# Dividing by the softmax's sum behind the value product, for the first five sequences of a fused attention and feed-forward kernel

### What does this kernel compute?

```python
def reference(x, ctx_512, g_xattn, g_ffn, q_norm_w, k_norm_w, w_out, W0, bias0, W1, bias1):
    x = x + tanh(g_xattn[0]) * attention(layernorm(x), ctx_512, ctx_512)
    x = x + tanh(g_ffn[0]) * ffn(layernorm(x))

def attention(q, k, v):
    q, k = rope(rms_norm(q, q_norm_w)), rope(rms_norm(k, k_norm_w))   # 16 heads and 4 groups of 32
    scores = einsum('bgnqd,bgkd->bgnqk', q, k) / sqrt(32)
    attn = softmax(where(causal, scores, -1e30), axis=-1)
    return einsum('bgnqk,bgkd->bgnqd', attn, v) @ w_out.T

def ffn(x):
    D = dot(float32(float16(x)), W0.T) + bias0                        # 512 -> 2048
    D = float16(gelu(D, approximate=False))
    return float16(dot(float32(D), W1.T) + bias1)                     # 2048 -> 512
```

### What does the change do?

For the first five sequences the exponentials are transposed without being divided. TensorE multiplies them with a block of ones (`add_exponentials`), which gives each sum in the place of every output element it divides; VectorE takes the reciprocal of that 128x512 tile from PSUM (`invert_sums`) and multiplies the value product by it in two halves (`scale_mixed`). ScalarE's exponentials then keep no sum. The first eight chunks of W0 are split by GpSimd, both parts, which also adds up the rope products from the third sequence on. The transposes of an early sequence take three banks in turn (the fourth group the first bank again), all ahead of the next scores, and the fillers in the loop go; ten stand ahead of it. The loads of the next inputs go ahead of the stores of W0's split. The sums need their own bank (`ps_ffn[1]`, `ps_proj` for the fifth).

```diff
-W0_CASTS = {-1: range(0, 2), 0: range(2, 5), 1: range(5, 6), 2: range(6, 7), 3: range(7, 8)}
-W0_SUBS = {0: range(0, 5), 5: range(5, 8)}
+W0_SPLITS = {0: (0, 1), 1: (2, 3), 2: (4, 5), 3: (6,), 4: (7,)}
...
+        ps_early = (ps_ffn[0], ps_ffn[1], ps_mixed, ps_ffn[0])
...
+        def sums_bank(s):
+            return ps_ffn[1] if s < EARLY - 1 else ps_proj
...
-            for f in range(5):
-                store_w0(f)
             for f in range(12, FC):
                 load_w0(f)
-            for f in range(5, SPLIT_EARLY):
-                load(f + 1)
+            for s in range(6, X_RING):
+                load(s)
+            for f in range(SPLIT_EARLY):
                 store_w0(f)
-            load(9)
...
+            def split_w0(f):
+                pool.wait_ge(w0_raw_landed[f], 16)
+                nc.gpsimd.tensor_copy(w_split[:, f, 0:D], w_raw[:, f, D:2 * D]).then_inc(w0_hi_early, 1)
+                pool.wait_ge(w0_hi_early, f + 1)
+                nc.gpsimd.tensor_tensor(w_split[:, f, D:2 * D], w_raw[:, f, D:2 * D],
+                                        w_split[:, f, 0:D].bitcast(FP32), ALU.subtract).then_inc(w0_split_early, 1)
...
-                if s > EARLY:
+                if s > 1:
                     pool.wait_ge(rope_products, 3 * s)
                     nc.gpsimd.tensor_tensor(qk_cos[:, :], qk_cos[:, :], qk_sin[:, :], ALU.add).then_inc(roped, 1)
...
-                    if h // PER_GROUP in sums_apart(s):
+                    if s < EARLY or h // PER_GROUP in sums_apart(s):
                         nc.scalar.activation(row, row, ACT.Exp, bias=minus_max[:, h:h + 1], scale=-1.0)\
                             .then_inc(exped, 1)
...
+            def invert_sums(s):
+                dve.wait_ge(sums_made, s + 1)
+
+                after(dve, mixed_copied, s)
+                nc.vector.reciprocal(inv_early[:, :], sums_bank(s)[:, :]).then_inc(sums_inverted, 1)
+
+            def scale_mixed(s):
+                dve.wait_ge(sums_inverted, s + 1)
+                dve.wait_ge(values_applied, s + 1)
+
+                after(dve, projected, s)
+                for half, made in ((0, mixed_begun), (1, mixed_copied)):
+                    cols = slice(half * D // 2, (half + 1) * D // 2)
+                    nc.vector.tensor_tensor(mixed_t[:, cols], ps_mixed[:, cols], inv_early[:, cols], ALU.mult)\
+                        .then_inc(made, 1)
...
+            normalise(1)
             for s in range(EARLY):
-                normalise(s + 1)
-                mask_and_max(s, (0, 1))
+                mask_and_max(s, (0,))
                 if s:
-                    copy_mixed(s - 1)
+                    invert_sums(s - 1)
+                mask_and_max(s, (1,))
+                if s:
+                    scale_mixed(s - 1)
                 mask_and_max(s, (2, 3))
-                invert(s, 0)
-                add_rope(s + 1)
-                if s < TILES:
-                    moments(s + 2)
+                if s == 0:
+                    add_rope(s + 1)
+                moments(s + 2)
                 if s >= 2:
                     normalise_x2(s - 2)
                 if s:
                     add_residual(s - 1)
+                    x2_statistics(s - 1)
+                normalise(s + 2)
...
+            def add_exponentials(s):
+
+                for g in range(GROUPS):
+                    pe.wait_ge(probs_copied[g], s + 1)
+                if s == 0:
+                    pe.wait_ge(ones_made, 1)
+                if sums_bank(s) is ps_proj:
+                    pe.wait_ge(residual_added, s)
+                for g in range(GROUPS):
+                    last = nc.tensor.matmul(sums_bank(s)[g * HD:(g + 1) * HD, :], ones[:, :], probs_t[:, g, :],
+                                            start=True, stop=True)
+                last.then_inc(sums_made, 1)
...
             scores(0)
             pe.wait_ge(rope_made, 1)
+            keep_busy(ps_ffn[0], 10)
             for s in range(EARLY):
                 if s:
+                    add_exponentials(s - 1)
                     apply_values(s - 1)
+                    if s >= 3:
+                        transpose_x(s - 3, s)
                     project(s - 1)
                 transpose_qk(s + 1)
-                transpose_probs(s, (0, 1))
+                transpose_probs(s, range(GROUPS))
                 scores(s + 1)
-                transpose_probs(s, (2, 3))
-                if s >= 2:
-                    transpose_x(s - 2, s)
+            transpose_x(TILES - 2, TILES)
+            add_exponentials(TILES)
             transpose_x(TILES - 1, TILES)
+            apply_values(TILES)
```

More of the change, by code:

```diff
@@ L85, in scaled_before @@
 def scaled_before(s):
-    return GROUPS * s - (2 if s > TILES else 0)
+    return GROUPS * (s - EARLY)
 def sums_apart(s):
@@ L129, in build @@
         ident16 = sb("ident16", [P, P], FP16)
+        ones = sb("ones", [P, HD])
+        inv_early = sb("inv_early", [P, D])
         w_out = sb("w_out", [P, PER_GROUP, D])
@@ L169, in build @@
         ps_ffn = banks[6:]
-        ps_x = [bank[:, :].bitcast(FP16)[:, 0:D].rearrange("p (k t) -> p k t", k=KC) for bank in (ps_mixed, ps_proj)]
+        ps_early = (ps_ffn[0], ps_ffn[1], ps_mixed, ps_ffn[0])
+        ps_x = [bank[:, :].bitcast(FP16)[:, 0:D].rearrange("p (k t) -> p k t", k=KC)
+                for bank in (ps_mixed, ps_proj, *ps_ffn)]
         x_landed = [sem(f"x_landed{r}") for r in range(X_RING)]
@@ L183, in build @@
         warm_made = sem("warm_made")
+        ones_made = sem("ones_made")
         const_zeroed = sem("const_zeroed")
@@ L206, in build @@
         scaled = sem("scaled")
-        scaled_by_dve = sem("scaled_by_dve")
+        sums_made = sem("sums_made")
+        sums_inverted = sem("sums_inverted")
+        mixed_begun = sem("mixed_begun")
         probs_transposed = sem("probs_transposed")
@@ L220, in build @@
         x_copied = sem("x_copied")
+        w0_hi_early = sem("w0_hi_early")
+        w0_split_early = sem("w0_split_early")
         w0_hi_done = sem("w0_hi_done")
@@ L232, in x_bank, with wait_split @@
         def x_bank(j):
-            return ps_x[j % 2 if j >= TILES else 1 if j < TILES - 1 else 0]
+            return ps_x[j % 2 if j >= TILES else 3 if j == TILES - 2 else 2]
+        def sums_bank(s):
+            return ps_ffn[1] if s < EARLY - 1 else ps_proj
+        def wait_split(eng, f):
+            if f < SPLIT_EARLY:
+                eng.wait_ge(w0_split_early, f + 1)
+            else:
+                eng.wait_ge(w0_split, f - SPLIT_EARLY + 1)
         def probs_of(s):
@@ L253, in store_w0 @@
             def store_w0(f):
-                sp.wait_ge(w0_split, f + 1)
+                wait_split(sp, f)
                 sp.dma_start(w0_split_out[f, :, :], w_split[:, f, :].bitcast(FP32)).then_inc(w0_stored[f], 16)
@@ L358, in scale_probs @@
             def scale_probs(s, g):
-                pool.wait_ge(inverted, 2 * s + g // 2 + 1)
+                pool.wait_ge(inverted, 2 * (s - EARLY) + g // 2 + 1)
                 rows = probs_of(s)[:, g * D:(g + 1) * D].rearrange("p (n k) -> p n k", k=P)
@@ L372, in _ @@
             nc.gpsimd.memset(mixed_t[:, :], 0.0).then_inc(warm_made, 1)
+            nc.gpsimd.memset(ones[:, :], 1.0).then_inc(ones_made, 1)
             pool.wait_ge(const_zeroed, 3)
@@ L387, in _ @@
             inverse_root(1)
-            for s in range(SEQS + 1):
+            for s in range(EARLY):
+                rope(s + 1)
+                for f in W0_SPLITS[s][:1] if s < TILES else ():
+                    split_w0(f)
+                inverse_root(s + 2)
+                for f in W0_SPLITS[s][1:]:
+                    split_w0(f)
+                if s:
+                    x2_inverse_root(s - 1)
+            for f in W0_SPLITS[TILES]:
+                split_w0(f)
+            for s in range(EARLY, SEQS + 1):
                 if s + 1 < SEQS:
@@ L396, in _ @@
                     scale_probs(s, 1)
-                if s == TILES:
-                    x2_inverse_root(s - 1)
                 if s + 2 < SEQS:
                     inverse_root(s + 2)
-                if s > TILES and s % TILES == 0:
+                if s % TILES == 0:
                     x2_inverse_root(s - 1)
-                if s < SEQS and s != TILES:
+                if s < SEQS:
                     scale_probs(s, 2)
@@ L423, in copy_probs @@
             def copy_probs(s, g):
-                bank = ps_ffn[g % 2] if s < EARLY else ps_scores[g]
+                bank = ps_early[g] if s < EARLY else ps_scores[g]
                 act.wait_ge(probs_transposed, GROUPS * s + g + 1)
                 after(act, values_applied, s)
+                if s <= EARLY:
+                    after(act, sums_made, s)
                 nc.scalar.activation(probs_t[:, g, :], bank[:, :], ACT.Copy).then_inc(probs_copied[g], 1)
@@ L478, in _ @@
             load_table(ACT.Exp, 0)
-            for f in W0_CASTS[-1]:
-                cast_w0(f)
             copy_queries(0)
```

(72 more changed lines are left out.)

### Where does the old version spend its time?

How to read it: one execution, slowest core, us unless ns; L and a number is a source line. 1 busy time by engine, 2 the same in 40 slices (tenths; PEclk the granted TensorE clock), 3 DMA queues, 4 the chain that set the end, 5 groups by cost and what they waited for, 6 DMA issues and landing times.

```text
span 421.0 us, 7026 instructions
## 1 busy us (share of the span) xinstructions
PE 396.5 (94%) x2244; PEld 283.9 (67%) x2244; DVE 256.0 (61%) x959; ACT 215.6 (51%) x665; POOL 171.4 (41%) x178
## 2 busy tenths in 40 slices
PE   8389998999959999999999999999999999999995
PEld 3355556575745777768586777768686767888884
DVE  5898888998898475483947274583845232322121
ACT  2788887968535153574957162675856101333000
POOL 4668883734949345180817254170803100000000
PEclk9799999999997999999999999999999999999999
DMA  6994000499710120437380110246370000683001
GB/s 175 336 370 148 2 3 0 145 366 414 271 50 2 37 77 25 129 129 232 112 269 22 56 59 26 76 144 218 132 255 2 25 26 25 225 292 108 26 25 50
DMA packets 28212, 53.51 MB, mean 127 GB/s; under 512 B 3088, under 2 KB 13456, under 8 KB 28048
## 3 DMA queue, kind: packets, MB, share of 16 engines
q1 hardware_dynamic: 27456, 52.97, 37.3%
q10 hardware_dynamic: 720, 0.10, 0.1%
HBM read 40.48 MB, written 12.58 MB: 126 GB/s over the span
## 4 chain that ended last, share of the span: by engine, by line
PE 65%; ACT 11%; DVE 9%; POOL 8%; issue 5%; DMA 2%; SPq 0%; POOLq 0%; DVEq 0%; ACTq 0%
PE bank L912 29%; PE bank L895 21%; PE bank L858 6%; ACT probs L438 4%; PE bank L812 4%; ACT L468 2%; POOL probs_odd L361 2%; ACT probs L435 2%; PE bank L846 2%; PE bank L830 2%; DVE w_split L641 2%; DMA ctx_ring<-in_ctx 2%; POOL probs L361 2%; DVE probs L564 1%; ACT hidden L464 1%
## 5 line engine op out<-in xcount | busy, mean ns | idle before, releaser
L912 PE MATMUL bank<-w_split,hidden 128*128 128x512 f32 x512 | 130.1, 407 | 0.0
L912 PEld LDWEIGHTS bank<-w_split,hidden 128*128 128x128 f32 x512 | 95.2, 190 | 29.5 <-issue 8.7
L895 PE MATMUL bank<-x_t,w_ring 128*128 128x512 f32 x384 | 93.2, 398 | 0.3
L895 PEld LDWEIGHTS bank<-x_t,w_ring 128*128 128x128 f32 x384 | 71.1, 188 | 21.6 <-issue 5.3
L438 ACT ACTIVATE probs<-probs,minus_max 128x128 f32<-128x128 f32 x176 | 67.9, 388 | 21.0 <-DVE minus_max L564 21.0
L464 ACT ACTIVATE hidden<-bank,bias 128x512 f16<-128x512 f32 x64 | 43.9, 686 | 63.3 <-PE bank L895 58.5
L361 POOL TENSOR_TENSOR probs<-probs,inv_sum 128x512 f32<-128x512 f32 x54 | 61.5, 1159 | 29.8 <-DVE inv_sum L587 29.8
L858 PE MATMUL bank<-w_out,mixed_t 128*128 128x512 f32 x128 | 58.5, 599 | 4.3 <-DVE mixed_t L610 4.2
L656 DVE CAST hidden<-hidden 128x512 fp32r<-128x512 f16 x64 | 32.6, 516 | 49.0 <-ACT hidden L464 49.0
L349 POOL TENSOR_TENSOR qk_cos<-qk_normed,rope_cos 128x640 f32<-128x640 f32 x15 | 23.3, 1556 | 93.5 <-DVE qk_normed L553 93.5
L564 DVE CUSTOM_DVE_ANT_0 probs<-bank,causal 128x128 f32<-128x128 f32 x224 | 49.2, 285 | 9.5 <-PE bank L830 9.5
(11 more groups left out here) (74 smaller groups left out, 459.4 us busy)
## 6 DMA issues: line engine op xcount, KB each, us to landing
w_ring<-w_split_out SPq DMA_DIRECT2D x48, 512.0 KB, 4.2
w_raw<-in_w_t SPq DMA_DIRECT2D x32, 256.0 KB, 6.5
w_split_out<-w_split SPq DMA_DIRECT2D x16, 512.0 KB, 7.5
x_ring<-in_x SPq DMA_DIRECT2D x16, 256.0 KB, 3.4
out<-x_ring SPq DMA_DIRECT2D x16, 256.0 KB, 2.0
ctx_ring<-in_ctx SPq DMA_DIRECT2D x16, 64.0 KB, 3.4
w_out<-in_w_out_t SPq DMA_DIRECT2D x1, 1024.0 KB, 8.3
norm_w<-in_q_norm_w SPq DMA_DIRECT2D x1, 256.0 KB, 3.4
```

Source lines behind the costliest of these rows:

```text
L895: last = nc.tensor.matmul(ps_ffn[f % 2][:, :], halves[:, cols], x_t[:, k, :], start=(k == 0 and half == 0), stop=(k == KC - 1 and half == 1))
L912: last = nc.tensor.matmul(ps_ffn[t % 2][:, :], hidden[:, f, t * P:(t + 1) * P], w_split[:, f, half * D:(half + 1) * D], start=(f == 0 and ...
```

### How fast was the old version?

| | |
|---|---|
| median of 3 runs | 423.58 us (421.5 to 423.93) |
| profiled execution | 422.77 us, its span 421.0 us |
| busy: TensorE | 396.5 us (94%) |
| busy: VectorE | 256.0 us (61%) |
| busy: ScalarE | 215.6 us (51%) |
| busy: GpSimd | 171.4 us (41%) |
| granted TensorE clock, mean | 0.984 |

### What did the forecast say?

The early sequences' loop through all engines, lengthened by a 3.3 us reciprocal, was taken to decide: four periods of 13.3 against 11.45 us cost 7.4, less 3.4 gained, perhaps 1 more in the sixth sequence; 428.5 us, range 419.5 to 433.

### Faster or slower?

The kernel now needs 2.7% more time.

The changed kernel takes 434.39 us (median of 4 runs, 432.49 to 436.28) against 423.55 us before (4 runs); the ratio is 1.0266, with a 95% interval of 1.0197 to 1.0335. It is 10.8 us slower: the interval lies above 1, but its lower end, 1.0197, leaves open whether the loss is over 2%. The profiled execution has a span of 434.3 us against 421.0, and a mean granted TensorE clock of 0.969 against 0.984.

The account below looks back on a forecast made before the run.

Parts of the forecast that it names:

- the ring: First five sequences: a loop of waits through all engines, starting one output projection every 11.45 us before the change.
- a period of 13.3 us: Early sequences, end of one batch of scores to the next: about 13.3 us with the reciprocal's 3.3, against 11.45 before.
- the term of 3.7 us for the projection: Early sequences on TensorE: the output projection counted at 3.7 us within the summed period of about 13.3 us.
- the 3.4 us gained once: Second sequence's masks on VectorE: start at about 23.2 us instead of 26.57, without five W0 subtractions; 3.4 us gained.
- four whole periods: Early sequences: four periods of about 13.3 us instead of 11.45, costing 7.4 us.
- the sum had 4: Early sequences: 7.4 us lost over four periods, less 3.4 us gained once, leaves 4 us.
- the busiest partner: Early sequences: GpSimd, scaling exponentials and making rope products, called TensorE's busiest partner; the change removes 4 scalings per sequence.
- the prediction had 5: Whole change: 4 us lost in the early periods, and perhaps 1 us more as the sixth sequence's masks wait for a reciprocal.
- The other side: Reciprocal at a column per cycle, 0.7 us: period about 10.8 us, kernel near 418; faster by over 1% had chance 0.12.
- The rival: Early sequences: added matmuls, missing fillers and GpSimd's W0 work lengthen the loop; with copies the kernel takes 421 to 434 us.

### Why was the prediction right in its direction and wrong in its size?

**The main cause.** The changed kernel, 10.8 us slower, is slower because of five reciprocals of 128x512 on VectorE, 3.36 us each, which TensorE has to wait for ahead of each early projection. With plain copies of 0.69 us in their place (the division left out), and every other part of the change kept, the kernel took 410.7 us, 12.3 us less than before. So the rest of the change gains 12.3 us and the reciprocals cost 23.7. About 13 of these are the waiting itself: the five holes ahead of the projections add up to 16.9 us in the changed kernel and 4.1 with copies, 12.8 us, and 5 times 3.36 - 0.69 is 13.3. About 11 are TensorE's clock: each hole of 2.4 to 3.95 us is followed by a projection of 5.3 to 6.75 us instead of 3.6 to 3.7, its granted clock 0.53 to 0.68, toward the lower of the two levels (1.2 GHz). The two terms add up to some 24, near the measured 23.7.

**Right: the cost of the reciprocal, on a rough estimate.** The prediction took 6 to 7 ns a column and 3.3 us for 512 columns, from a row of 195 ns on 8 columns set against 154 ns for one column of a simple operation. Measured: 3355 ns. The two rows by themselves give 41 ns over 7 columns, 5.9 ns each and 3.1 us in all; the prediction went above them without saying why, and was nearer for it. Beside it, the Trainium skill, "VectorE: DVE Perf Modes", section "First, the fixed hardware budget", says that the reciprocal is an iterative divide with a repeat count of 8; the trace agrees in kind, at 3355 / 689 = 4.9 times a copy of the same tile from PSUM.

**Right: where it stands.** The prediction put it in the ring, between the sums and the projection, and summed a period of 13.3 us. With fillers in the gap, which keep the clock up and change nothing else, the period was 12.90 us.

**Wrong: the term of 3.7 us for the projection.** The prediction took the projection's time from the kernel before, where only 0.81 us of idle time stood ahead of it and its fillers ran between its steps. Its sum holds the new hole of over 3 us, but not that the clock would fall behind it. Four projections took 5.33, 6.59, 5.40 and 6.75 us, 9.3 us in all above the sum, and the fifth 5.37 us. That is the miss: 434.4 us was measured where 428.5 was forecast, above a range that ended at 433 (two of its four executions, 432.5 and 432.7, lay inside). With seven filler calls ahead of each of the four projections the kernel took 424.5 us, which shows this term by itself: 9.9 us. The Trainium skill, "TensorE: Matmul & The Clock Gate", section "What's actually happening", says that the clock follows how busy the array has been recently, between 1.2 and 2.4 GHz; the granted clock here, 0.55 in the second projection and 1.00 in the transposes and scores behind it, agrees.

**Wrong, and hidden in the sum: the 3.4 us gained once.** The prediction let the second sequence's masks start 3.4 us earlier, since VectorE makes no W0 subtractions ahead of them, and took these 3.4 us off four whole periods. TensorE, kernel before:

```profile
21.99 1.40 PE L830 MATMUL bank<-k_t,q_t 32*128 32x128 f32 x32
...
28.99 3.70 PE L858 MATMUL bank<-w_out,mixed_t 128*128 128x512 f32 x8 [1.28 <-DVE mixed_t L610]
```

The masks did start earlier, at 23.39 us instead of 26.57. But the four periods are counted from the second sequence's scores, so the first of them holds these masks already, and the scores started at 21.78 us against 21.99. The late masks had cost the kernel before little: its first projection waited 1.28 us where the next ones waited 0.81. With the changed kernel's holes filled, the sixth sequence's scores started at 73.48 us against 67.93 before, 5.5 us later where the sum had 4: the four periods cost 5.9 us and not 7.4, and the head start was 0.3 us and not 3.4.

**Misread: the busiest partner.** The prediction called GpSimd that, from rows that show TensorE alone. By busy time it was the least busy of four engines from 59 to 70 us (6.97 of 11 us, VectorE 9.59). It did set the pace of the kernel before, though: from 40 to 62 us its scalings, rope products and roots make up 69% of the chain of waits. In the chain of the changed kernel from 28 to 60 us GpSimd has no part, as VectorE and TensorE are what remains of the ring.

**Too pessimistic elsewhere.** The errors partly cancelled: of the miss of 5.9 us, the clock behind four holes is 9.9, and all the rest came out some 4 us better than forecast. With the clock held the change costs 1.5 us (424.5 against 423.0), where the prediction had 5. The period was 0.4 us shorter than summed. A further gain, not foreseen, lies later, in the woven stage, where scores wait for VectorE to copy the probabilities of the sequence before. TensorE, kernel before:

```profile
126.12 2.09 PE L830 MATMUL bank<-k_t,q_t 32*128 32x128 f32 x32 [5.08 <-DVE probs_t L594]
```

and the same scores in the kernel after:

```profile
139.93 1.17 PE L861 MATMUL bank<-k_t,q_t 32*128 32x128 f32 x32 [3.22 <-DVE probs_t L620]
```

The hole shrinks from 5.08 to 3.22 us, and the scores behind it, 2.09 us before, run in 1.17: 2.8 us together. In the kernel before, three of the eight W0 chunks had their remainders made in the sixth sequence, not in the first five, and VectorE waited there for late input for 0.52 us. Both are gone, which fits, but which of the two shortened the hole was not tried.

**The other side, mispriced.** The prediction named a reciprocal of 0.7 us as the way to a faster kernel, with 418 us. The run with copies of 0.69 us is that case, and it took 410.7 us. Its first projection started 3.1 us earlier (25.91 against 28.99), much as forecast, and the period was 10.29 us instead of the 10.8 assumed. The larger part of the difference lies where nothing was expected: from the seventh sequence's scores (97.27 us before, 89.51 with copies) to the projection behind the later hole (132.76 and 120.41) it won 4.6 us. The hole was 3.28 us instead of 5.08, and the work behind it ran at a granted clock of 1.00, where the kernel before had 0.57.

**The rival.** That the added matmuls for the sums (1.06 us per sequence), the missing fillers or the W0 splits on GpSimd made the ring long is refuted by the run with copies, which keeps all three. The converse holds too: one unused reciprocal per early sequence in the otherwise unchanged kernel before made it 25.5 us slower (448.5 us), with four holes of 4.03 us and projections of 6.5 to 6.8 us behind them.

### What carries over to other kernels?

Price a reciprocal by its columns: 6.5 ns each here, against 1.3 ns for a copy from PSUM. Dividing after the product is worth having, but the layout of the sums matters: the kernel before inverted a sequence's 2048 sums once, as two tiles of 128x8, 0.2 us each, where the changed one held every sum in 32 partitions of a 128x512 tile and took 3.4 us. When a new wait opens ahead of TensorE's work, reckon with a slower run of what follows: here waits 2.4 to 2.6 us longer brought another 1.6 to 3.05 us each with them, and filler matmuls in four of the holes gave 9.9 us back.

### What did the runs show of the hardware that was not expected?

The clock's fall depends on more than the length of the hole ahead. In the changed kernel holes of 3.95, 3.75, 3.41 and 3.41 us are followed by projections of 5.33, 6.59, 5.40 and 6.75 us, and one of 2.37 us by 5.37 us. Two projections with the same hole of 3.41 us differ by 1.35 us. With the extra reciprocal in the kernel before, a hole of 2.94 us, longer than that of 2.37, cost nothing:

```profile
104.75 3.70 PE L863 MATMUL bank<-w_out,mixed_t 128*128 128x512 f32 x8 [2.94 <-DVE mixed_t L615]
```

And in the woven stage the same hole of 3.28 us stands in two runs, with a different outcome. TensorE with copies in place of the reciprocals:

```profile
116.36 1.17 PE L861 MATMUL bank<-k_t,q_t 32*128 32x128 f32 x32 [3.28 <-DVE probs_t L620]
117.46 1.06 PE L886 MATMUL bank<-probs_t,ctx_ring 128*32 128x512 f32 x8
118.45 2.11 PE L966 MATMUL bank<-w_split,hidden 128*128 128x512 f32 x8
```

and in the changed kernel with fillers in the early holes:

```profile
130.95 1.17 PE L861 MATMUL bank<-k_t,q_t 32*128 32x128 f32 x32 [3.28 <-DVE probs_t L620]
132.05 1.53 PE L886 MATMUL bank<-probs_t,ctx_ring 128*32 128x512 f32 x8
133.51 3.22 PE L969 MATMUL bank<-w_split,hidden 128*128 128x512 f32 x8
```

The granted clock was 1.00 from 116.4 to 120.4 us of the first and 0.69 from 130.95 to 136.5 us of the second. So a hole of this size puts the clock at risk and does not settle it. In the run with copies, holes of 0.8 to 1.34 us without any filler in the loop left the granted clock at 1.00. The changed kernel's runs, from 432.5 to 436.3 us, spread more than those with fillers (424.4 to 426.1) and had differing mean clocks (0.969 in the profiled one, 0.976 in the one of 432.49 us), which fits a clock that falls at slightly different moments, but was not looked at closer.

GpSimd split a chunk of W0 in 609 ns for the cast and 1345 ns for the subtraction, ran for 10.15 of the 11 us from 15 to 26 us, and still ended no wait of TensorE in the early sequences.
